# Attention's constants in a load of their own, the first state's du and dBu on VectorE, and new ranks, in a state-space, attention and expert kernel

## The chip, the cores and the metric

One core of a Trainium2 chip. The time is the device time of one execution in microseconds, and less is better. The profiled execution is taken by the hardware profiler; its "span" runs from its first to its last instruction.

## The reference

Everything is float32. `x` is (4, 256, 256), `ctx` is (4, 256, 128): batch, position, feature.

```python
x = x + mamba(ctx, z=layernorm(x))        # state-space layer
x = x + moe(layernorm(x))                 # 8 experts, top 2, projection, rms norm
x = x + xattn(layernorm(x), ctx)          # (x @ softmax(q k^T) over the feature axis)
x = x + lowrank(layernorm(x))             # 8 low-rank maps mixed by a softmax

# mamba, for each batch, 256 channels, 16 states:
xin   = in_proj @ ctx^T;  u = silu(causal_conv4(xin) + conv_b)
dt, B, C = x_proj @ u                     # 8, 16 and 16 rows over positions
delta = softplus(dt_proj @ dt + b);  A = -exp(A_log)
h_n[t] = h_n[t-1] * exp(delta[t] * A_n) + (delta[t] * u[t]) * B_n[t]
y[t]   = sum_n h_n[t] * C_n[t] + D * u[t];   y = y * silu(z)

# xattn, for each batch: q = Wq f + bq, k = Wk f + bk with f = ctx
att = softmax(q k^T);  x_m = x_norm @ att^T
```

## The kernel before

The state-space layer runs once for each of the 4 batches. Channels lie on the 128 partitions in two halves, so one tile of a batch is 128 x 512 (two halves of 256 positions). For each of the 16 states n: ScalarE writes `dA = exp(delta * A_n)` into a PSUM bank (line 619, two instructions), GpSimd writes `dBu = du * B_n` (line 472), VectorE scans the bank in place (line 807), VectorE multiplies by `C_n` (line 820, written `g` in the ranks), and TensorE transposes the product and adds it up in PSUM (line 999, `gT`). `dA`, `dBu` and the product have two buffers each, so state n waits for state n - 2. One scan runs over both halves; the first `delta` of the second half is set to a huge value (`restart`) so that its decay is zero there. When the 16 states are through, VectorE forms the gated product (`gated`, line 827) and GpSimd adds `x` (`x1`, line 481).

Ahead of the states of a batch: TensorE computes the convolution (`xc`), ScalarE and VectorE form `u` (line 764), TensorE multiplies by `x_proj` (`dtBC`), ScalarE copies the result, SP stores the rows of B and C to DRAM (line 390) and loads them back spread over all partitions, in four parts of four states each, B and C apart, 512 KB a load (line 400, `BC`). TensorE computes `dt`, ScalarE its softplus in three steps (abs, exp, log: lines 571, 574, 577), VectorE `delta` (line 768), GpSimd `du = delta * u` and the restart value (lines 457 and 459).

Attention over the context does not depend on any of this. For each batch: TensorE `q` (q and k), ScalarE's bias copies (lines 586 and 587), TensorE `en`, VectorE `amax` (line 796), ScalarE `aexp` (line 592), VectorE `arec`, ScalarE `att`, TensorE and ScalarE `attT`. The rest of the network runs on 8 units of 128 rows (two for each batch): `xn1`, the router, four expert chunks of six matmuls (`expert`, `silu`, `eg`), the sums of the chunks (`esum` on GpSimd), `combT`, `proj`, `yv`, `x2`, `xn2T`, `xm` (attention's result), `x3`, `h1`, `lg2`, `vx`, `avx`, `o`, `xout`. The expert weights are prepared in the kernel: eight pieces are shifted on GpSimd (line 451) and split on VectorE into a rounded part (`experts_hi`, line 786) and a rest (`experts_lo`, line 790).

Constants come in two tables, `early` and `late`. `late` (128 x 3900 floats, 1950 KB) holds attention's WqT, WkT, bq and bk first, then the router, proj, the norms and the last layer's weights.

Each engine walks its own list: a table `WHEN` gives for each piece of work and each batch or unit its rank in that engine's list, and the engine issues the pieces by rank. Engines meet only through semaphores, so a piece that waits holds back all pieces behind it on its engine. The first ranks of before are:

```python
sp:   BC_rows.0 x.0 late.0 BC.0 BC1.0 router_b.0 BC2.0 BC3.0 expert_b.0 BC_rows.1 ...
pool: shift0 shift1 du.0 g_rstd.0 shift2 g_rstd.1 dBu0.0 dBu1.0 dBu2.0 g_rstd.2 dBu3.0 ...
act:  uth.0 dtBC.0 sp_abs.0 sp_exp.0 sp_log.0 dA0.0 zn.0 dA1.0 zth.0 q.0 ...
dve:  u.0 hi0 delta.0 hi1 g_stats.0 g_stats.1 lo0 hi2 lo1 gate.0 g_stats.2 scan0.0 g0.0 amax.0 ...
pe:   xc.0 dtBC.0 dt.0 zT.0 q.0 skip.0 en.0 xc.1 gT0.0 ...
```

Of the kernel before, what the change touches and what calls it, by code (L numbers as in the profile page):

```python
# [28 lines left out]
ALU = mybir.AluOpType  # L29
# [3 lines left out]
P = 128  # L33
B, L, D, C = 4, 256, 256, 128
H = D // P
# [20 lines left out]
         ("Dskip", H), ("A_log", H * DS), ("ident", P)]  # L56
LATE = [("WqT", P), ("WkT", P), ("bq", 1), ("bk", 1), ("router", H * E), ("router_b", E), ("proj", H * D),
# [31 lines left out]
        "att": ((14, 24, 39, 48),), "attT": ((17, 26, 41, 50),), "xn1": ((51, 66, 94, 109, 143, 163, 182, 192),),  # L89
        "xh": ((53, 70, 97, 123, 146, 165, 183, 198),), "gth": ((55, 79, 110, 126, 152, 170, 186, 199),),  # L90
        "silu": ((58, 82, 112, 130, 154, 172, 188, 202), (60, 85, 115, 134, 155, 176, 189, 203), (62, 87, 118, 138,
            158, 178, 193, 208), (65, 92, 120, 141, 161, 181, 195, 209)),
        "combT": ((71, 101, 124, 145, 168, 187, 201, 214),), "yss": ((75, 105, 128, 150, 179, 190, 207, 216),),
        "xn2T": ((77, 113, 137, 160, 184, 194, 213, 219),), "xn3": ((90, 129, 149, 175, 196, 204, 217, 222),),
        "xn3T": ((93, 131, 156, 177, 197, 205, 218, 223),), "h1": ((99, 135, 159, 180, 200, 210, 220, 224),),
        "alpha": ((106, 140, 164, 185, 206, 212, 221, 226),), "avxT": ((119, 148, 169, 191, 211, 215, 225, 227),),
    },
    "dve": {
        "u": ((0, 22, 73, 131),), "experts_hi": ((1,), (3,), (7,), (45,), (46,), (48,), (60,), (72,)),
        "delta": ((2, 43, 109, 156),), "g_stats": ((4, 5, 10, 129),),  # L100
        "experts_lo": ((6,), (8,), (44,), (57,), (67,), (69,), (71,), (75,)), "gate": ((9, 55, 118, 241),),
        "scan": ((11, 59, 124, 195), (14, 64, 133, 201), (17, 74, 137, 204), (19, 77, 139, 214), (23, 84, 143, 219),
# [27 lines left out]
        "logit": ((43, 62, 89, 113, 138, 157, 181, 197),),  # L130
        "expert": ((44, 63, 94, 116, 139, 161, 182, 198), (46, 69, 97, 120, 143, 166, 183, 199), (49, 74, 103, 122,
            148, 170, 187, 204), (52, 78, 106, 128, 150, 174, 188, 205)),
        "combT": ((54, 84, 111, 131, 158, 178, 192, 212), (58, 86, 112, 133, 160, 179, 195, 214)),
# [37 lines left out]
def build(nc, early, late, experts, expert_b, dt_projT, ctxT, x, out):  # L171
    with ExitStack() as stack:
# [31 lines left out]
        eg = eth  # L204
# [217 lines left out]
        def _(pool):  # L422
# [16 lines left out]
            def slot(at):  # L439
# [723 lines left out]
```

## Time and profile before

| | us |
|---|---|
| median of 3 runs | 257.01 |
| lowest and highest | 256.44, 259.94 |
| profiled execution, own time | 255.63 |
| its span | 253.8 |

| engine | busy us | share of the span |
|---|---|---|
| TensorE, matmuls | 209.9 | 83% |
| VectorE | 201.2 | 79% |
| ScalarE | 182.5 | 72% |
| GpSimd | 177.8 | 70% |

DVE, ACT, POOL, PE and PEld in the rows are VectorE, ScalarE, GpSimd, TensorE's matmuls and its weight loads; SPq is the DMA queue of SyncE. In a timeline a row begins with the start and the duration in us, and ends with the idle time of the engine before it and what released it. L12 is line 12 of the kernel. Times count from the span's start.

### The profile page before, as it was taken

The page shows a single profiled execution, that of the slowest core. Times are in us where ns is not written, and L with a number is a line of the kernel's source. Part 1 is how long each engine was busy: PE and PEld are TensorE (multiplying, and loading weights), DVE is VectorE, ACT ScalarE, POOL GpSimd, SP SyncE. Part 2 cuts the span into 40 slices and gives each one's busy share as a digit, 9 for nine tenths or more (in the row PEclk, how much of TensorE's full clock was granted, in tenths as well). Part 3 has the DMA queues.
Part 4 walks back from the last instruction along what each step waited for, and adds up shares of the span by engine and source line. Part 5 has one row for each costly group of instructions (what it writes and reads, how often), then busy time and mean ns, then how long its engine had stood idle before and what let it go on. Part 6 is the DMA issues. An engine that isn't in the chain of part 4 may idle for free.

```text
span 253.8 us, 3943 instructions
## 1 busy us (share of the span) xinstructions
PE 209.9 (83%) x1100; PEld 163.0 (64%) x1100; DVE 201.2 (79%) x386; ACT 182.5 (72%) x426; POOL 177.8 (70%) x243
## 2 busy tenths in 40 slices
PE   8641978457879858978977989999999999999884
PEld 6421856335657546856755778787688688678562
DVE  2226699999999999999999999999999564445421
ACT  2247387697795999699998979869878586783330
POOL 1037689876677988899979988998984775463400
PEclk9955699956999999999997999999999999999999
DMA  7969828009501980006934000000000000000001
GB/s 238 412 251 339 285 68 265 3 8 290 204 4 46 287 336 0 3 0 157 403 134 142 0 3 23 0 0 25 0 0 22 3 0 21 4 1 21 22 3 41
DMA packets 7572, 25.76 MB, mean 102 GB/s; under 512 B 980, under 2 KB 2813, under 8 KB 7037
## 3 DMA queue, kind: packets, MB, share of 16 engines
q1 hardware_dynamic: 7550, 25.51, 28.8%
q8 instruction: 9, 0.15, 0.2%
q14 instruction: 13, 0.11, 0.1%
HBM read 24.33 MB, written 1.18 MB: 101 GB/s over the span
## 4 chain that ended last, share of the span: by engine, by line
DVE 23%; PE 19%; issue 14%; ACT 6%; POOL 5%; DVEq 0%; POOLq 0%; ACTq 0%
DVE dA L807 10%; PE hE L914 6%; DVE hC L820 3%; PE dA L914 3%; PE pB L914 3%; DVE ew_raw L741 3%; PE pA L914 1%; PE pP L914 1%; ACT ew_raw L633 1%; PE pB L1006 1%; ACT dA L619 1%; POOL dBu L472 1%; PE dA L1006 1%; PE pP L1058 1%; PE yT L999 1%
## 5 line engine op out<-in xcount | busy, mean ns | idle before, releaser
L472 POOL TENSOR_TENSOR dBu<-du,Brep 128x512 f32<-128x512 f32 x64 | 82.6, 1299 | 14.8 <-DVE dA L807 12.7
L807 DVE TENSOR_TENSOR_SCAN dA<-dA,dBu 128x512 f32<-128x512 f32 x64 | 77.1, 1216 | 1.7 <-POOL dBu L472 1.7
L619 ACT ACTIVATE dA<-delta,negA_n 128x256 f32<-128x256 f32 x128 | 55.1, 466 | 17.6 <-DVE hC L820 17.4
L999 PE MATMUL yT<-early_sb,hC 128*128 128x128 f32 x256 | 40.1, 287 | 7.7 <-DVE hC L820 7.4
L820 DVE TENSOR_TENSOR hC<-dA,Crep 128x512 f32<-128x512 f32 x64 | 42.6, 675 | 0.4
L999 PEld LDWEIGHTS yT<-early_sb,hC 128*128 128x128 f32 x256 | 31.1, 146 | 16.7 <-DVE hC L820 11.6
L633 ACT ACTIVATE ew_raw<-ew_raw,whalf 128x256 f32<-128x256 f32 x64 | 35.0, 594 | 4.4 <-POOL whalf L508 3.5
L914 PE MATMUL hE<-ew_hi,xh 128*128 128x512 f32 x64 | 29.0, 453 | 1.4 <-DVE ew_raw L741 1.4
L741 DVE TENSOR_TENSOR ew_raw<-hE,ew_raw 128x512 f32<-128x512 f32 x32 | 21.7, 677 | 7.0 <-ACT ew_raw L633 7.0
L914 PE MATMUL hE<-ew_hi,xl 128*128 128x512 f32 x64 | 25.6, 401 | 0.0
L914 PE MATMUL hE<-ew_lo,xh 128*128 128x512 f32 x64 | 25.5, 399 | 0.0
L451 POOL TENSOR_TENSOR ew_raw<-ew_raw,ew_last 128x512 f32<-128x512 f32 x8 | 10.5, 1324 | 14.8 <-DMA ew_last<-experts 14.8
L628 ACT ACTIVATE ew_raw<-hE 128x512 f32<-128x512 f32 x32 | 18.7, 584 | 2.4 <-PE hE L914 2.2
L914 PEld LDWEIGHTS hE<-ew_hi,xh 128*128 128x128 f32 x64 | 12.4, 193 | 4.2 <-DVE ew_raw L741 2.1
L914 PE MATMUL pP<-ctx,early_sb 128*128 128x256 f32 x64 | 14.5, 379 | 0.0
L914 PEld LDWEIGHTS hE<-ew_lo,xh 128*128 128x128 f32 x64 | 12.3, 192 | 2.9
L914 PEld LDWEIGHTS hE<-ew_hi,xl 128*128 128x128 f32 x64 | 12.4, 194 | 2.0 <-issue 0.2
L914 PEld LDWEIGHTS pP<-ctx,early_sb 128*128 128x128 f32 x64 | 12.4, 194 | 1.9
L515 POOL TENSOR_TENSOR ew_raw<-ew_raw 128x512 f32<-128x512 f32 x8 | 10.3, 1286 | 4.3 <-DVE ew_raw L741 4.3
L518 POOL TENSOR_TENSOR ew_raw<-ew_raw 128x512 f32<-128x512 f32 x8 | 10.3, 1292 | 2.4 <-DVE ew_raw L741 2.2
L914 PE MATMUL pB<-late_sb,ew_raw 128*128 128x256 f32 x48 | 11.6, 385 | 0.0
L434 POOL TENSOR_TENSOR brstd<-bmv,neg_half 128x1 f32<-128x1 f32 x8 | 4.8, 599 | 6.8 <-DVE bmv L737 6.6
(176 smaller groups left out, 452.3 us busy)
## 6 DMA issues: line engine op xcount, KB each, us to landing
Brep<-BC_rows SPq DMA_DIRECT2D x16, 512.0 KB, 7.5
Crep<-BC_rows SPq DMA_DIRECT2D x16, 512.0 KB, 8.4
ew_raw<-experts SPq DMA_DIRECT2D x1, 2048.0 KB, 10.5
late_sb<-late SPq DMA_DIRECT2D x1, 1950.0 KB, 9.5
ew_last<-experts SPq DMA_DIRECT2D x1, 1024.0 KB, 12.5
xin<-x SPq DMA_DIRECT2D x1, 1024.0 KB, 5.3
out<-ew_raw SPq DMA_DIRECT2D x8, 128.0 KB, 1.9
early_sb<-early SPq DMA_DIRECT2D x1, 641.0 KB, 4.3
```

The source lines that it names most:

```text
L451: nc.gpsimd.tensor_tensor(expert_piece(ew_raw, k), expert_piece(ew_raw, k), expert_piece(ew_last, k % (PIECES // H)), ALU.subtract).then_i ...
L472: nc.gpsimd.tensor_tensor(dBu[:, n % 2], du[:, b % 2], rows(Brep, b, n).unsqueeze(1).to_broadcast([P, H, L]), ALU.mult).then_inc(dBu_done. ...
L515: nc.gpsimd.tensor_tensor(esum, eg[:, 0], eg[:, 1], ALU.add).then_inc(esum_done.sem, 1)
L518: nc.gpsimd.tensor_tensor(esum, esum, eg[:, c], ALU.add).then_inc(esum_done.sem, 1)
L619: i = fn(halves(dA[n % 2][:, :])[:, h], delta[:, b % 2, h], ACT.Exp, scale=negA_n[:, h * DS + n:h * DS + n + 1])
L628: fn(eth[:, c], hE[(c + 1) % 2][:, :], ACT.Tanh, scale=0.5).then_inc(eth_done.sem, 1)
L633: i = fn(eth[:, c, k * D:(k + 1) * D], eth[:, c, k * D:(k + 1) * D], ACT.Identity, scale=w, bias=w)
L741: v.tensor_tensor(eg[:, c], hE[(c + 1) % 2][:, :], eth[:, c], ALU.mult).then_inc(eg_done.sem, 1)
L807: v.tensor_tensor_scan(out=dA[n % 2][:, :], data0=dA[n % 2][:, :], data1=dBu[:, n % 2].rearrange("p h l -> p (h l)"), initial=0.0, op0=ALU ...
L820: v.tensor_tensor(hC[:, n % 2], halves(dA[n % 2][:, :]), rows(Crep, b, n).unsqueeze(1).to_broadcast([P, H, L]), ALU.mult).then_inc(g_done. ...
L914: return nc.tensor.matmul(out_, lhsT, rhs, start=first, stop=last, **kw)
L999: i = nc.tensor.matmul(halves(yT[:, :])[:, k, h * P:(h + 1) * P], hC[:, n % 2, h, k * P:(k + 1) * P], ident, is_transpose=True, start=Fals ...
```

## The change

Five edits.

1. The first 258 columns of `late` (WqT, WkT, bq, bk; 132 KB) get a load and a semaphore of their own, issued ahead of the experts. The rest of `late` is loaded at rank 4 of SP, behind the first two parts of B and C, where before all of it was at rank 2, ahead of them.
2. TensorE's first `q` waits for the small load; its first `proj` waits for the rest.
3. `du` and the restart value of batch 0 are made by VectorE (`first_du`), and so is `dBu` of state 0 of batch 0 (`first_dBu`). GpSimd keeps all others. Its first `dBu` (state 1) waits for VectorE's.
4. All rank tables are new. In them attention of batch 0 comes earlier: TensorE runs `q` right behind `xc`, and `en` between `dtBC` and `dt`; ScalarE runs `aexp` between `sp_exp` and `sp_log`. On SP, B's and C's third part of batch 0 goes ahead of `router_b`.
5. Behind the opening the order of pieces shifts by a few places nearly everywhere.

The first ranks of the new tables:

```python
sp:   BC_rows.0 x.0 BC.0 BC1.0 late.0 BC2.0 BC_rows.1 BC3.0 BC.1 router_b.0 BC1.1 BC2.1 expert_b.0 ...
pool: shift0 shift1 shift2 g_rstd.0 dBu1.0 shift3 g_rstd.1 dBu2.0 dBu3.0 ...
act:  uth.0 q.0 dtBC.0 sp_abs.0 sp_exp.0 aexp.0 sp_log.0 dA0.0 att.0 zn.0 dA1.0 zth.0 dA2.0 ...
dve:  u.0 amax.0 delta.0 arec.0 hi0 first_du g_stats.0 hi1 first_dBu scan0.0 g_stats.1 g0.0 scan1.0 gate.0 g1.0 g_stats.2 ...
pe:   xc.0 q.0 dtBC.0 en.0 dt.0 attT.0 zT.0 skip.0 gT0.0 ...
```

And around the last scans of batch 3, before and after:

```python
dve before: g13.3 eg.5 xout.2 scan14.3 scan15.3 g14.3 g15.3 eg1.5 yv.4 gated.3 eg2.5 ...
dve after:  g13.3 eg.5 g14.3 xout.2 eg1.5 scan15.3 gate.3 g15.3 eg2.5 gated.3 eg3.5 yv.4 ...
pool before: dBu15.3 b_rstd.3 esum.5 x1.3 esum1.5 m_rstd.6 ...
pool after:  dBu15.3 esum.5 esum1.5 x1.3 ynw.4 m_rstd.6 ...
pe before:  gT15.3 h1.3 expert3.5 lg2.3 vx.3 xn1T.6 combT.5 combT1.5 ...
pe after:   gT15.3 h1.3 proj.4 combT.5 lg2.3 combT1.5 vx.3 xn1T.6 proj.5 ...
```

The code itself, without the tables:

```diff
+ATT = 2 * P + 2
@@ sync
             sp.dma_start(ctx[:, 1:, DC - 1:], ctxT[:, 1:]).then_inc(ctx_in, 16)
+            sp.dma_start(late_sb[:, 0:ATT], late[:, 0:ATT]).then_inc(att_in, 16)
             sp.dma_start(ew_raw[:, :], experts).then_inc(experts_in, 16)
...
                 if at("late") == 0:
-                    sp.dma_start(late_sb[:, :], late).then_inc(late_in, 16)
+                    sp.dma_start(late_sb[:, ATT:], late[:, ATT:]).then_inc(late_in, 16)
@@ gpsimd
                 if (b := at("du")) is not None:
+                    b += 1
                     wait(pool, delta_done, b)
...
                     if (b := at("dBu", n)) is None:
                         continue
+                    if n == 0:
+                        b += 1
...
                     if n == 0:
                         wait(pool, du_done, b)
+                    if n == 1 and b == 0:
+                        wait(pool, dBu_done, b, 1)
@@ vector
+                if at("first_du") == 0:
+                    wait(dve, delta_done, 0)
+                    wait(dve, u_done, 0)
+                    v.tensor_tensor(du[:, 0], delta[:, 0], u[:, :, :], ALU.mult).then_inc(du_done.sem, 1)
+                    wait(dve, du_done, 0)
+                    v.memset(delta[:, 0, 1, 0:1], RESTART).then_inc(restart_set.sem, 1)
+                if at("first_dBu") == 0:
+                    wait(dve, B_in[0][0], 0)
+                    wait(dve, du_done, 0)
+                    v.tensor_tensor(dBu[:, 0], du[:, 0], rows(Brep, 0, 0).unsqueeze(1).to_broadcast([P, H, L]), ALU.mult).then_inc(dBu_done.sem, 1)
@@ tensor
                 if (b := at("q")) is not None:
                     if b == 0:
-                        pe.wait_ge(late_in, 16)
+                        pe.wait_ge(att_in, 16)
...
                 if (j := at("proj")) is not None:
+                    if j == 0:
+                        pe.wait_ge(late_in, 16)
                     wait(pe, combT_done, j)
```

## Rows read from the trace of the kernel before

**Rows 1.** Stretches: length, busy by engine (instructions), TensorE's granted clock, DMA share, GB/s
```profile
0.00:29.56 29.56, 17.28 (x54) 13.24 (x55) 10.49 (x27) 13.01 (x23) 10.16 (x24) 0.73 0.85 311
29.56:187.80 158.24, 132.53 (x731) 103.22 (x730) 156.69 (x267) 131.22 (x308) 136.41 (x164) 0.95 0.29 99
...
205.00:235.00 30.00, 29.90 (x160) 24.11 (x159) 15.01 (x42) 20.84 (x52) 16.84 (x32) 1.00 0.03 10
```

**Rows 2.** Timeline of the opening, up to the first scan
```profile
11.83 0.69 DVE L764 SCALAR_TENSOR_TENSOR u<-uth,uhalf 128x512 f32<-128x512 f32 x1 [4.91 <-ACT uhalf L561]
12.58 1.22 PE L914 MATMUL pP<-u,early_sb 128*40 128x256 f32 x4 [2.47 <-DVE u L764]
...
14.36 2.04 PE L914 MATMUL pP<-dtBC,dtp 41*128 41x256 f32 x4 [0.56 <-ACT dtBC L567]
14.61 0.42 SPq L402 DMA_DIRECT2D xin<-x  x1
15.07 0.43 SPq L404 DMA_DIRECT2D late_sb<-late  x1
...
16.11 0.58 SPq L400 DMA_DIRECT2D Brep<-BC_rows  x1
...
19.67 0.69 DVE L768 SCALAR_TENSOR_TENSOR delta<-pP,sp_abs 128x512 f32<-128x512 f32 x1 [0.85 <-ACT sp_abs L577]
20.28 0.42 DVE L786 CAST ew_hi<-ew_raw 128x512 fp32r<-128x512 f32 x1
...
20.61 0.74 DVE L746 BATCH_NORM_STATS2 lnst<-xin 128x6 f32<-128x256 f32 x2
21.39 0.27 DVE L750 BATCH_NORM_AGGREGATE gmv<-lnst 128x2 f32<-128x9 f32 x2
21.73 0.87 ACT L619 ACTIVATE dA<-delta,negA_n 128x256 f32<-128x256 f32 x2
...
24.24 0.77 DVE L790 TENSOR_TENSOR ew_lo<-ew_raw,ew_hi 128x512 fp32r<-128x512 f32 x1
...
24.50 1.08 POOL L434 TENSOR_TENSOR grstd<-gmv,neg_half 128x2 f32<-128x2 f32 x1
...
28.19 2.49 POOL L472 TENSOR_TENSOR dBu<-du,Brep 128x512 f32<-128x512 f32 x2 [1.88 <-DMA Brep<-BC_rows]
...
29.56 1.23 DVE L807 TENSOR_TENSOR_SCAN dA<-dA,dBu 128x512 f32<-128x512 f32 x1 [1.66 <-POOL dBu L472]
```

**Rows 3.** DMA issues at 14.5 to 15.5 and 16 to 16.6: KB, us to landing
```profile
late_sb<-late SPq DMA_DIRECT2D x1, 1950.0 KB, 9.5
xin<-x SPq DMA_DIRECT2D x1, 1024.0 KB, 5.3
...
Brep<-BC_rows SPq DMA_DIRECT2D x1, 512.0 KB, 12.0
```

**Rows 4.** Timeline, the gated product of batch 3
```profile
195.14 0.69 DVE L827 SCALAR_TENSOR_TENSOR y<-yT,gate 128x512 f32<-128x512 f32 x1
```

**Rows 5.** Chain of waits from 190 us: start, us, what
```profile
196.17 1.26 POOL x L481
...
207.47 2.85 PE hE L914 x12
```

**Rows 6.** A stretch of the opening, columns as in rows 1
```profile
12.60:16.50 3.90, 3.24 (x8) 1.52 (x8) 0.00 (x0) 0.44 (x2) 0.45 (x1) 0.59 0.47 147
```

**Rows 7.** Timeline, attention of batch 0
```profile
28.80 1.82 PE L914 MATMUL hE<-kT,qT 128*128 128x256 f32 x4
...
32.44 0.45 ACT L592 ACTIVATE aexp<-hE,amax 128x256 f32<-128x256 f32 x1
...
33.24 0.19 ACT L592 ACTIVATION_READ_ACCUMULATOR aexp<-hE,amax 128x1 f32 x1
```

**Rows 8.** The tile Brep up to 60 us, seven loads
```profile
DMA to landing us min/median/max: 3.7/7.8/13.6
```

**Rows 9.** Costliest groups: count, then busy us, mean ns, idle before
```profile
L741 DVE TENSOR_TENSOR ew_raw<-hE,ew_raw 128x512 f32<-128x512 f32 x32 | 21.7, 677 | 7.0 <-ACT ew_raw L633 7.0
```

More of the change, by code:

```diff
@@ L65 @@
     "sp": {
-        "BC_rows": ((0, 9, 13, 18),), "x": ((1,),), "late": ((2,),),
-        "BC": ((3, 10, 15, 20), (4, 11, 16, 21), (6, 12, 17, 22), (7, 14, 19, 23)), "router_b": ((5,),),
-        "expert_b": ((8,),), "store": ((24, 25, 26, 27, 28, 29, 30, 31),),
+        "BC_rows": ((0, 6, 13, 19),), "x": ((1,),),
+        "BC": ((2, 8, 15, 20), (3, 10, 16, 21), (5, 11, 17, 22), (7, 14, 18, 24)), "late": ((4,),),
+        "router_b": ((9,),), "expert_b": ((12,),), "store": ((23, 25, 26, 27, 28, 29, 30, 31),),
@@ L69 @@
     },
     "pool": {
-        "experts_shift": ((0,), (1,), (4,), (13,), (16,), (17,), (20,), (23,)), "du": ((2, 27, 53, 80),),
-        "g_rstd": ((3, 5, 9, 69),),
-        "dBu": ((6, 29, 57, 91), (7, 30, 59, 94), (8, 31, 60, 97), (10, 34, 64, 100), (11, 35, 66, 103), (12, 36, 68,
[4 rows of a table removed]
-        "esum": ((43, 63, 85, 99, 117, 127, 140, 145), (45, 67, 87, 101, 118, 129, 141, 148)),
-        "ynw": ((51, 75, 95, 110, 132, 137, 146, 152),), "yrms": ((52, 76, 93, 109, 131, 138, 147, 153),),
-        "a_rstd": ((58, 84, 98, 116, 135, 142, 150, 154),), "b_rstd": ((62, 89, 106, 126, 139, 144, 151, 155),),
+        "experts_shift": ((0,), (1,), (2,), (5,), (13,), (15,), (19,), (23,)), "g_rstd": ((3, 6, 28, 67),),
@@ new lines @@
+        "dBu": ((26, 55, 89), (4, 27, 56, 92), (7, 30, 59, 93), (8, 32, 60, 96), (9, 33, 64, 101), (10, 36, 65, 102),
[3 rows of a table added]
+        "gates": ((34, 53, 71, 91, 109, 121, 133, 144),),
+        "esum": ((39, 62, 78, 98, 115, 125, 137, 146), (42, 63, 80, 100, 117, 126, 138, 148)),
+        "xn1b": ((41, 47, 75, 97, 107, 122, 131, 143),), "ynw": ((48, 70, 86, 106, 128, 132, 142, 150),),
+        "yrms": ((51, 74, 90, 108, 130, 136, 145, 151),), "a_rstd": ((57, 81, 95, 113, 134, 140, 147, 152),),
+        "b_rstd": ((66, 87, 103, 123, 139, 141, 149, 153),),
@@ L81 @@
     },
     "act": {
-        "uth": ((0, 15, 49, 86),), "dtBC": ((1, 20, 56, 88),), "sp_abs": ((2, 28, 67, 95),),
-        "sp_exp": ((3, 32, 72, 100),), "sp_log": ((4, 33, 74, 103),),
[4 rows of a table removed]
[L89 to L96, printed above, removed]
+        "uth": ((0, 18, 48, 84),), "q": ((1, 19, 30, 43),), "dtBC": ((2, 21, 52, 89),), "sp_abs": ((3, 25, 68, 93),),
@@ new lines @@
+        "sp_exp": ((4, 31, 70, 94),), "aexp": ((5, 23, 35, 45),), "sp_log": ((6, 34, 74, 99),),
[3 rows of a table added]
+        "att": ((8, 26, 38, 47),), "zn": ((9, 16, 46, 114),), "zth": ((11, 41, 77, 141),),
+        "attT": ((13, 28, 40, 51),), "xn1": ((50, 64, 91, 119, 140, 164, 183, 195),),
+        "xh": ((53, 71, 97, 121, 143, 167, 184, 198),), "gth": ((55, 78, 102, 127, 151, 170, 187, 200),),
+        "silu": ((57, 81, 106, 132, 154, 173, 189, 204), (59, 85, 109, 134, 157, 174, 190, 207), (62, 87, 111, 137,
+            161, 177, 192, 210), (65, 92, 117, 139, 163, 179, 194, 212)),
@@ L97 @@
+        "combT": ((69, 98, 120, 145, 168, 182, 197, 214),), "yss": ((76, 105, 128, 150, 181, 186, 199, 218),),
+        "xn2T": ((86, 116, 136, 155, 185, 193, 211, 219),), "xn3": ((100, 125, 149, 176, 196, 202, 215, 222),),
+        "xn3T": ((103, 129, 156, 178, 201, 205, 217, 223),), "h1": ((108, 131, 159, 180, 203, 208, 220, 225),),
+        "alpha": ((112, 142, 165, 188, 206, 213, 221, 226),), "avxT": ((122, 148, 171, 191, 209, 216, 224, 227),),
     },
     "dve": {
-        "u": ((0, 22, 73, 131),), "experts_hi": ((1,), (3,), (7,), (45,), (46,), (48,), (60,), (72,)),
@@ L100 @@
-        "delta": ((2, 43, 109, 156),), "g_stats": ((4, 5, 10, 129),),
-        "experts_lo": ((6,), (8,), (44,), (57,), (67,), (69,), (71,), (75,)), "gate": ((9, 55, 118, 241),),
-        "scan": ((11, 59, 124, 195), (14, 64, 133, 201), (17, 74, 137, 204), (19, 77, 139, 214), (23, 84, 143, 219),
[6 rows of a table removed]
-            122, 193, 272)), "amax": ((13, 27, 40, 63),), "arec": ((15, 29, 50, 66),), "router_shift": ((18,),),
-        "split_small": ((34,),), "gated": ((62, 126, 196, 275),),
-        "m_stats": ((65, 80, 134, 147, 211, 237, 277, 280),), "m_mv": ((68, 85, 136, 150, 213, 239, 278, 285),),
@@ L112 @@
-        "xl": ((76, 104, 144, 183, 220, 252, 284, 304),), "top": ((79, 108, 152, 186, 224, 255, 286, 306),),
-        "gap": ((81, 111, 157, 188, 227, 257, 288, 307),), "topf": ((83, 116, 160, 190, 229, 260, 290, 309),),
[3 rows of a table removed]
-        "a_stats": ((113, 163, 199, 238, 287, 303, 320, 334),), "a_mv": ((115, 170, 202, 242, 291, 305, 321, 335),),
-        "x3": ((125, 177, 207, 248, 295, 308, 328, 337),), "b_stats": ((128, 179, 212, 263, 296, 311, 330, 338),),
-        "b_mv": ((130, 181, 215, 265, 298, 313, 331, 339),), "lg2": ((148, 205, 246, 279, 310, 322, 340, 344),),
@@ L120 @@
-        "lmax": ((151, 208, 249, 281, 312, 325, 341, 345),), "avx": ((166, 218, 253, 292, 317, 326, 342, 346),),
-        "lrec": ((192, 230, 262, 289, 323, 329, 343, 348),), "xout": ((194, 233, 268, 301, 327, 336, 347, 349),),
+        "u": ((0, 26, 72, 130),), "amax": ((1, 29, 42, 62),), "delta": ((2, 49, 112, 154),),
+        "arec": ((3, 32, 50, 64),), "experts_hi": ((4,), (7,), (17,), (20,), (61,), (67,), (73,), (75,)),
+        "first_du": ((5,),), "g_stats": ((6, 10, 15, 145),), "first_dBu": ((8,),),
@@ new lines @@
+        "scan": ((9, 59, 126, 198), (12, 63, 129, 204), (16, 74, 137, 210), (19, 85, 140, 215), (22, 86, 146, 222),
[6 rows of a table added]
+            123, 197, 275)), "gate": ((13, 58, 117, 274),),
+        "experts_lo": ((23,), (38,), (44,), (47,), (69,), (71,), (76,), (79,)), "router_shift": ((35,),),
+        "split_small": ((52,),), "gated": ((60, 127, 200, 277),),
+        "m_stats": ((65, 81, 132, 138, 205, 225, 280, 283),), "m_mv": ((68, 83, 134, 162, 208, 231, 282, 285),),
+        "xl": ((77, 105, 147, 183, 220, 257, 287, 307),), "top": ((80, 108, 150, 190, 228, 260, 290, 312),),
@@ new lines @@
+        "gap": ((82, 110, 152, 192, 230, 262, 291, 313),), "topf": ((84, 114, 155, 196, 233, 264, 293, 314),),
[3 rows of a table added]
+        "a_stats": ((121, 169, 199, 237, 286, 300, 316, 336),), "a_mv": ((124, 172, 201, 243, 292, 304, 322, 337),),
+        "x3": ((136, 177, 212, 251, 298, 308, 327, 339),), "b_stats": ((139, 180, 219, 261, 299, 309, 328, 340),),
+        "b_mv": ((143, 184, 221, 266, 302, 310, 329, 342),), "lg2": ((165, 209, 249, 281, 317, 326, 341, 346),),
+        "lmax": ((168, 211, 253, 288, 319, 330, 343, 347),), "avx": ((173, 218, 256, 294, 320, 332, 344, 348),),
@@ L122 @@
+        "lrec": ((182, 234, 259, 301, 323, 333, 345, 350),), "xout": ((191, 238, 271, 306, 324, 338, 349, 351),),
     },
     "pe": {
[6 rows of a table removed]
[L130 to L133, printed above, removed]
[5 rows of a table removed]
[6 rows of a table added]
+        "expert": ((44, 63, 88, 115, 138, 163, 183, 198), (46, 67, 90, 122, 143, 164, 184, 203), (49, 73, 97, 124,
+            149, 168, 187, 204), (52, 78, 101, 128, 153, 169, 188, 208)),
@@ L139 @@
+        "combT": ((54, 83, 107, 133, 157, 175, 192, 213), (57, 85, 108, 134, 159, 177, 193, 214)),
[5 rows of a table added]
     },
@@ L327, in build @@
             sem(n) for n in ("first_in", "early_in", "late_in", "ctx0_in", "ctx_in", "x_in", "dtp_in"))
+        att_in = sem("att_in")
         experts_in, expert_b_in, router_last_in, router_b_in = (sem(n) for n in ("experts_in", "expert_b_in", "router_last_in", "router_b_in"))
```

54 rows, old and new, of the table WHEN are left out of this document.

## The prediction

> **What bounds the kernel now.** I read the busy time by stretches first. From the first scan at 29.56 us to 187.8 us VectorE is busy 156.69 of 158.24 us; from 205 to 235 us TensorE is busy 29.90 of 30.00 [rows 1]. So there are three parts: an opening that waits, a long middle in which VectorE sets the pace, and a tail that TensorE sets. Then the timeline of the opening. It shows the chain to the first scan: x_proj, dt, the softplus on ScalarE, delta, du, dBu; and GpSimd's first dBu standing until 28.19 us because its row of B is not there [rows 2]. The DMA issues say why: B's first part leaves at 16.11 us and lands 12.0 us later, at 28.1. Ahead of it are x, landed at 14.61 + 5.3 = 19.9, and the late constants, landed at 15.07 + 9.5 = 24.6 [rows 2, 3]. Last the end of the middle: the gated product of batch 3 starts at 195.14 us [rows 4], and in the chain of waits behind it the longest links are matmuls, 2.85 us in one piece [rows 5].
>
> **The measure.** Where VectorE never rests, an earlier start is worth only the idle time that it removes. VectorE is busy 10.49 of the first 29.56 us [rows 1], so idle for 19.07. What counts is the idle time before the first scan afterwards, and the VectorE work added before the last gated product.
>
> **Step 1, attention's constants alone.** 128 x 258 floats are 132 KB; at the opening's 311 GB/s [rows 1] they hold back experts and all behind by 0.4 us. They go right behind the contexts, ahead of 3 MB of experts, so I let them land by 10 us (estimate), when xc ends; q then fits into TensorE's pause up to 12.58 [rows 2]. If they landed after 12.58, x_proj would stand behind q, and each microsecond would cost one.
>
> **Step 2, attention of batch 0 inside the softplus chain.** ScalarE's copies of q and k are two 256-column writes, under 1 us as dA's pair (0.87 [rows 2]), done while x_proj runs to 13.80. But TensorE now runs en between x_proj and dt. At 12.6 to 16.5 us its clock is mostly at the lower of its two levels, 1.2 GHz (granted share 0.59 of 2.4 GHz [rows 6]), where en takes 1.82 us [rows 7]. dt starts at 15.6 instead of 14.36 and, at 2.04 us, ends at 17.65 instead of 16.40: 1.25 us late. VectorE's amax (0.68) fits in at 15.6. ScalarE has aexp between exp and log, 33.24 + 0.19 - 32.44 = 1.0 us [rows 7]. So delta starts 1.25 + 1.0 = 2.25 us later, at 19.67 + 2.25 = 21.9, and ends at 22.6. I count no table load more: aexp takes the function of the exp before it. The other bound is a TensorE at 2.4 GHz here: en and dt halve and save 1.93 us.
>
> **Step 3, du and dBu of state 0 on VectorE.** The trace shows neither on VectorE. Nearest are u (0.69 us) and the experts' subtraction (0.77), of the same shape with two operands in SBUF [rows 2]. I take 0.69 for each, u being the commoner case; bounds are 0.6 and 1.25, one of GpSimd's dBu. VectorE then does: delta to 22.6, arec 0.16, a cast 0.42, du 0.69, a memset of one column 0.1, two statistics 0.74 and aggregation 0.27, a cast 0.42, dBu 0.69. That ends at 26.1; with a few hand-overs the first scan starts at **26.3**, 3.3 us earlier. Beside it, hidden: table load and first dA, which in before end 2.24 us after delta (21.73 + 0.87 - 20.36 [rows 2]), so at 24.9; and GpSimd's second dBu (1.25) during the first scan (1.23).
>
> **Step 4, late behind two parts of B and C.** B's first part came 28.1 - 24.6 = 3.5 us after late landed. Behind x alone that is 19.9 + 0.4 + 3.5 = 23.8 us, before VectorE wants it at 25.4. Bounds: 16.11 + 3.7 = 19.8 by the quickest landing, and 7.8, the median, behind x: 28.1 [rows 8]. Late is next asked for by router_shift (now behind scan 8 of batch 0) and by unit 0's proj, both far behind; I let it land near 32. SP now passes the third part of B and C ahead of router_b, so nothing of batch 0 is behind that wait. router_b at rank 9 holds batch 1's second part until router_shift; batch 1's state 4 is wanted some 20 us later.
>
> **Step 5, what VectorE has to do.** Up to 26.3 us it has been busy 2.36 (opening memset, conv weights, small constants) + 0.69 u + 0.68 amax + 0.69 delta + 0.16 + 0.84 casts + 0.69 + 0.1 + 1.01 + 0.69 = 7.9 us. Idle is 26.3 - 7.9 = 18.4: only **0.67 us less** than 19.07. The rest of the 3.3 us is work put off: a cast, two subtractions, two pairs of statistics and a gate, some 4.5 us, against 0.84 of amax and arec done early. By the ranks, VectorE has du, dBu and eg 2 of unit 5 more ahead of the last gated product, and yv of unit 4 less: 0.69 + 0.1 + 0.69 + 0.68 [rows 9] - 0.4 (yv estimated from two 256-column statistics at 0.74) = **1.76 us more**. GpSimd is spared 2.6 us; it is busy 136.41 of the middle's 158.24 us [rows 1], so that is worth nothing.
>
> **Step 6, the tail.** Behind the last transposes of batch 3 TensorE no longer owes expert chunk 3 of unit 5 (12 matmuls 2.85 [rows 5], six 1.42) but still owes unit 4's proj (four matmuls of 256 columns, as en, at twice its clock 0.91): **0.51 us less**. On GpSimd the x1 of batch 3 now stands behind both sums of unit 5. It starts at 196.17 in before [rows 5], 1.0 us after the gated product does, and would by the new order start about as long behind it; I cost it at nothing, at most 1.3.
>
> Sum: -0.67 + 1.76 - 0.51 = +0.6 us, on the own time of 255.63: 256.2 (span 254.4). The median of the runs shown is 257.01, 1.4 above that own time, so I say **257.6**.
>
> The Trainium skill (SBUF — State Buffer, Who interferes with whom) speaks against Step 3: a VectorE instruction with two SBUF inputs and a GpSimd instruction that reads SBUF shut each other out. Rows agree in kind: the subtraction at 24.24 took 0.77 us, and GpSimd's g_rstd of two columns beside it 1.08 [rows 2]. By the rule du or dBu could stand up to 0.7 us behind g_rstd, and the sum would be +1.2.
>
> **The rivals.**
> - *TensorE keeps 2.4 GHz through en and dt.* The share of 0.59 says that the clock fell some 0.7 us into that stretch [rows 6]; q now fills 0.9 us of the pause ahead of it. If it stays up, the first scan comes at 24.4, provided B lands by 23.5, and idle falls by 1.9 more: 255.7. Against: most of the pause stays. The Trainium skill (TensorE: Matmul & The Clock Gate, Part 1) ties the clock to how busy the array has lately been, which points this way.
> - *The head start reaches the end.* If the 4.5 us put off fell into gaps, all 3.3 us would remain on the median: 253.7. Against: the whole middle has 1.55 us of gaps [rows 1], and the new ranks still hold that work ahead of the last scan.
> - *The rows of B set the start again: slower.* This decides from a landing at 25.4 us on. With 28.1 (Step 4) the first scan is at 28.8 and idle grows by 2.5: 260.1. For: a landing of B took 13.6 us [rows 8]. Against: that one had over 3 MB ahead.
> - *Stalls of the new order in middle or tail*, at no one place: the old order leaves 1.55 us on VectorE and 0.1 on TensorE in their stretches [rows 1], so a new one can hardly gain but can lose 2 to 5: 259.5 to 262.5.
>
> **How the numbers follow.** Forecast 0.45, 2.4 GHz 0.2, head start kept 0.1, late rows 0.08, stalls 0.13, beyond both ends 0.04. The range runs from the head start kept, 253.7, to 260.5, past the late rows and into the stalls; it leaves out about 0.15. Some 2%, 5.1 us, is what a measurement here can tell from no change. Faster needs below 251.9, more than any case gives: 0.05. Slower needs above 262.1, the end of the stalls: 0.09. Within: 0.86.
>
> **What would show it.** Step 2: dt ends near 17.7 and delta starts near 21.9, with a granted share near 0.5 at 13 to 17 us. Step 3: du and dBu on VectorE near 0.69 each, first scan near 26.3. Step 4: B's first part lands before 25.4, late near 32. Step 5: VectorE busy about 7.9 us up to the first scan, the last gated product near 196.2. Step 6: TensorE without gaps from about 197 to 235. A first scan well away from 26.3, VectorE waits of over 4 us in the middle, or gaps of TensorE behind 200 us would make the prediction wrong.

## The result, and the profile after

| | before | changed |
|---|---|---|
| median of 18 runs, us | 256.23 | 253.86 |
| lowest and highest | 253.94, 259.94 | 253.09, 255.95 |
| profiled execution, own time and span | 255.63, 253.8 | 254.88, 252.9 |

The ratio of the times is 0.9943, with a 95% interval of 0.9917 to 0.9970: the changed kernel is faster by 0.6%, some 1.5 us. I had forecast 0.6 us more, not less. The time is inside the range of 253.7 to 260.5, at its lowest edge. The range stood on a median of 257.01 for before, which is 256.23 here with more runs; compared by the ratio, the time answers to 257.01 * 0.9943 = 255.5 on the forecast's scale.

The stretches of both kernels, cut at the first scan and at the gated product of batch 3 (length; then busy time with instruction counts of TensorE's matmuls, weight loads, VectorE, ScalarE, GpSimd; granted clock; DMA share; GB/s). Before, beside the row of its opening in [rows 1]:

```profile
29.56:195.14 165.58, 139.53 (x771) 109.11 (x770) 164.03 (x281) 137.16 (x321) 140.37 (x170) 0.96 0.28 96
195.14:253.80 58.66, 53.05 (x278) 40.64 (x276) 26.65 (x79) 32.36 (x83) 27.32 (x51) 1.00 0.04 12
```

The changed kernel, and last its stretch that answers to [rows 6]:

```profile
0.00:23.02 23.02, 12.29 (x44) 8.94 (x44) 7.10 (x20) 11.22 (x22) 5.26 (x16) 0.90 0.88 319
23.02:194.37 171.35, 145.56 (x782) 113.96 (x783) 168.59 (x290) 141.04 (x325) 143.15 (x176) 0.93 0.29 103
194.37:252.90 58.53, 53.41 (x276) 40.02 (x274) 26.31 (x79) 31.39 (x80) 26.18 (x50) 1.00 0.04 12
12.60:16.50 3.90, 2.47 (x10) 1.35 (x8) 0.69 (x1) 1.74 (x4) 0.34 (x1) 1.00 0.76 248
```

The first scan starts at 23.02 us, not at the forecast 26.3 and 6.5 us ahead of before. VectorE's idle time ahead of it is 23.02 - 7.10 = 15.92 instead of 19.07. Its work up to the gated product is 7.10 + 168.59 = 175.69 instead of 10.49 + 164.03 = 174.52. Between first scan and gated product it idles 2.76 instead of 1.55. So the gated product moves by -3.15 + 1.17 + 1.21 = -0.77 us, from 195.14 to 194.37, and the rest is as long as before, 58.53 to 58.66.

This is the account of one execution, and one of the longer ones: 12 of the 18 took 253.09 to 254.04 us, this one 254.88. The second profile of the changed kernel, further down, has its gated product at 192.43.

The last row says where the largest part of the 3.3 us between the forecast first scan and the measured one comes from: the granted clock is 1.00 at 12.6 to 16.5 us, where it was 0.59. The timeline of the opening (start, duration, engine, line, operation; idle time ahead and its cause), against [rows 2] and [rows 7]:

```profile
5.73 3.69 PE L932 MATMUL pP<-ctx,early_sb 128*128 128x256 f32 x16
...
9.26 1.03 PE L932 MATMUL hE<-ctx,late_sb 128*128 128x256 f32 x4
...
11.89 1.06 PE L932 MATMUL pP<-u,early_sb 128*40 128x256 f32 x4 [1.60 <-DVE u L772]
12.88 1.13 PE L932 MATMUL hE<-kT,qT 128*128 128x256 f32 x4
...
13.94 1.13 PE L932 MATMUL pP<-dtBC,dtp 41*128 41x256 f32 x4
...
19.24 0.69 DVE L776 SCALAR_TENSOR_TENSOR delta<-pP,sp_abs 128x512 f32<-128x512 f32 x1 [4.51 <-ACT sp_abs L585]
...
20.25 0.68 DVE L780 TENSOR_TENSOR du<-delta,u 128x512 f32<-128x512 f32 x1
...
22.10 0.79 POOL L437 TENSOR_TENSOR grstd<-gmv,neg_half 128x2 f32<-128x2 f32 x1 [2.22 <-DVE gmv L758]
...
22.23 0.69 DVE L786 TENSOR_TENSOR dBu<-du,Brep 128x512 f32<-128x512 f32 x1
...
23.02 1.23 DVE L825 TENSOR_TENSOR_SCAN dA<-dA,dBu 128x512 f32<-128x512 f32 x1
```

q runs at 9.26 to 10.29 in TensorE's pause, en takes 1.13 us and dt 1.13 instead of 1.82 and 2.04. dt ends at 15.07 where I had 17.65, 2.6 us earlier: en and dt are 1.60 us shorter and x_proj 0.16 (1.06 us, in before 1.22), and x_proj started 0.7 us earlier (11.89, in before 12.58), because xc itself did. Delta starts at 19.24 where I had 21.9. du and dBu take 0.68 and 0.69 us, as forecast; the way from delta's start to the first scan is 3.8 us, 0.6 less than I had.

### The profile page after: what moved, and what is told of

It reads as the page before. It is cut to its first block and busy times, and to the rows that moved or that the text cites. A ratio compares the mean times of both kernels' runs of the same rounds, so it can differ in the third digit from the quotient of the medians.

```text
span 252.9 us, 3945 instructions
## 1 busy us (share of the span) xinstructions
PE 211.3 (84%) x1100; PEld 162.9 (64%) x1100; DVE 202.0 (80%) x389; ACT 183.7 (73%) x426; POOL 174.6 (69%) x240
## 5 line engine op out<-in xcount | busy, mean ns | idle before, releaser
L1017 PE MATMUL yT<-early_sb,hC 128*128 128x128 f32 x256 | 41.5, 296 | 8.7 <-DVE hC L838 8.5
L1017 PEld LDWEIGHTS yT<-early_sb,hC 128*128 128x128 f32 x256 | 32.0, 151 | 18.6 <-DVE hC L838 13.4
L932 PE MATMUL pP<-ctx,early_sb 128*128 128x256 f32 x64 | 14.5, 380 | 0.0
L938 PE MATMUL hE<-early_sb,aexp 128*128 128x128 f32 x16 | 3.5, 360 | 8.2 <-ACT aexp L606 8.2
## 6 DMA issues: line engine op xcount, KB each, us to landing
late_sb<-late SPq DMA_DIRECT2D x1, 1821.0 KB, 11.6
```

The source lines that it names most:

```text
L932: return nc.tensor.matmul(out_, lhsT, rhs, start=first, stop=last, **kw)
L1017: i = nc.tensor.matmul(halves(yT[:, :])[:, k, h * P:(h + 1) * P], hC[:, n % 2, h, k * P:(k + 1) * P], ident, is_transpose=True, start=Fals ...
```

## Experiments

Each is compared with the kernel before on the same chip. What the profiles show is gathered in the table behind them. "Ranks" are written as lists, as in the section on the change.

**Loads alone.** The kernel before with the first two edits; du and dBu stay on GpSimd, and all other ranks are old.

```diff
-sp: BC_rows.0 x.0 late.0 BC.0 BC1.0 router_b.0 ...      # late whole
+sp: BC_rows.0 x.0 BC.0 BC1.0 late.0 router_b.0 ...      # late from column 258
```

> The kernel before with the two load edits alone: attention's constants ahead of the experts, late behind the first two parts of B and C; all other ranks and GpSimd's du and dBu as before. Clock theory (the changed kernel gains because TensorE keeps 2.4 GHz through the opening, so that delta comes early): the first dBu waits for rows 1.9 us less, the first scan comes near 27.7 us, ratio to before about 0.993 to 0.995. Load theory (early rows of B are the whole gain): the same ratio as the changed kernel, 0.994, and nothing left for the clock. Order theory (the new ranks in the middle and tail gain it): ratio 1.00.

Ratio 0.9965 (0.9937 to 0.9993). The first scan comes at 27.83; the clock share at 12.6 to 16.5 is 0.59 and delta starts at 19.67, both as before. The loads alone give about half of the gain, by the rows of B. That is no proof against the load theory by the time alone, whose interval holds 0.994; the next ones decide. The profiled execution, 255.67 us where the median is 254.23, shows little of the gain: VectorE idles 1.56 us less ahead of the first scan and 1.63 more behind it.

**The pause fed with idle matmuls, in the kernel before.**

```diff
+                    if b == 0:
+                        for _ in range(6):
+                            mm(pB[:, 0:L], warm[:, 0:P], warm, True, True)   # right behind xc
```

> The kernel before with six more idle matmuls on TensorE right behind xc of batch 0 (1.4 us at 2.4 GHz), in the pause in which it waited for u. They compute nothing that is used. Clock theory: the granted share at 12.6 to 16.5 us rises from 0.59 to near 1.00, dt takes 1.1 us instead of 2.0 and delta starts 0.9 to 1.3 us earlier than 19.67, near 18.6; the first scan stays at 29.5, since the rows of B land at 28.1, and so does the time: ratio 1.00. If the clock does not hang on what fills the pause: share 0.6 and delta at 19.7.

```profile
12.60:16.50 3.90, 1.91 (x8) 0.90 (x6) 0.00 (x0) 1.72 (x4) 0.00 (x0) 0.96 0.60 180
```

The stretch of that kernel: share 0.96, dt in 1.10 us. Ratio 0.9995 (0.9958 to 1.0032). The added matmuls took 2.75 us, not the expected 1.4, and filled the whole pause. So the clock hangs on what fills the pause, and alone it brings nothing while B's rows land late. Delta did not come earlier as I had expected: its log was ready at 18.3, but VectorE stood in a hi cast until 20.1. Of this more below.

**q and en behind dt, in the changed kernel.**

```diff
-pe:  xc.0 q.0 dtBC.0 en.0 dt.0 attT.0 ...
+pe:  xc.0 dtBC.0 dt.0 q.0 en.0 attT.0 ...
-act: uth.0 q.0 dtBC.0 sp_abs.0 sp_exp.0 aexp.0 sp_log.0 dA0.0 ...
+act: uth.0 dtBC.0 sp_abs.0 sp_exp.0 q.0 sp_log.0 dA0.0 aexp.0 ...
-dve: u.0 amax.0 delta.0 arec.0 ... scan0.0
+dve: u.0 delta.0 amax.0 ... scan0.0 arec.0
```

> The changed kernel with q and en of batch 0 behind dt on TensorE, the copies of q behind sp_exp, aexp behind the first dA, amax behind delta and arec behind the first scan: the pause ahead of x_proj is empty again. Clock theory: share at 12.6 to 16.5 near 0.6, dt 2.0 us, yet delta near 19.0, because en and aexp are out of the chain; time within 0.5 us of the changed kernel. If the clock was no effect of q: share 1.00 and delta near 17.5.

```profile
12.60:16.50 3.90, 3.34 (x9) 1.57 (x8) 0.00 (x0) 0.44 (x2) 0.00 (x0) 0.55 0.59 181
```

The share falls to 0.55, dt takes 2.04 us again and the first scan comes at 25.56. Ratio 1.0063 (1.0015 to 1.0111), 3 us above the changed kernel. The clock part of the expectation holds; the time does not. I had put ScalarE's two copies of q ahead of the log, and they waited for q at the slow clock: 0.74 idle and 0.84 of work that I had not counted. So this kernel empties the pause, but by its time it does not tell what the clock alone is worth.

**en alone behind dt.** As the one above, but q stays behind xc on TensorE and behind uth on ScalarE.

> The changed kernel with q still behind xc, but en behind dt, aexp behind the first dA, amax behind delta and arec behind the first scan. Clock theory: share 1.00, dt ends near 14.6, delta starts near 17.7, VectorE then fills up to the landing of B (20.3) and first_dBu ends near 22.2: first scan 22.3 instead of 23.0, end 0.5 us earlier than the changed kernel, ratio 0.992 to before. If B's rows or GpSimd hold it: first scan 23.0 and no change.

Ratio 1.0023 (0.9987 to 1.0058). Share 1.00, the log ends at 18.30 and delta starts at 18.33, 0.9 us earlier than in the changed kernel. But this time B took 6.4 us to land, at 22.90, and first_dBu waited 0.54 us for it: first scan at 23.75. The cast behind delta took 0.89 us instead of 0.40 beside GpSimd's last shift. A shorter chain has nothing to gain behind these rows.

**Late first again, in the changed kernel.**

```diff
-sp: BC_rows.0 x.0 BC.0 BC1.0 late.0 BC2.0 ...
+sp: BC_rows.0 x.0 late.0 BC.0 BC1.0 BC2.0 ...
```

> The changed kernel with the big late load back ahead of the rows of B and C on SP. Idle-time theory (what counts is VectorE's idle time ahead of the first scan): B lands near 28 us, first_dBu and with it all of VectorE waits for it, first scan near 28.9 instead of 23.0, and the end comes 5.5 to 6 us later: ratio about 1.017 to before. Order theory: the rest of the ranks carries the gain, ratio 0.995 to 1.00.

```profile
26.46 0.69 DVE L821 TENSOR_TENSOR dBu<-du,Brep 128x512 f32<-128x512 f32 x1 [3.50 <-DMA Brep<-BC_rows]
```

VectorE waits 3.50 us for the rows; first scan 27.26, last gated product 199.35, ratio 1.0132 (1.0083 to 1.0181). The idle-time theory names place and sign; the size is smaller, as B landed near 26, not 28. Of the 4.98 us by which the gated product is later than in the changed kernel, 3.58 are idle time ahead of the first scan, 0.27 behind it, and 1.13 are work, which the theory had left alone. The new order of the rest carries no gain by itself.

**du and dBu of state 0 on GpSimd again, in the changed kernel.**

```diff
-dve:  u.0 amax.0 delta.0 arec.0 hi0 first_du g_stats.0 hi1 first_dBu scan0.0 ...
+dve:  u.0 amax.0 delta.0 arec.0 hi0 g_stats.0 hi1 scan0.0 ...
-pool: shift0 shift1 shift2 g_rstd.0 dBu1.0 ...
+pool: shift0 shift1 shift2 du.0 dBu0.0 g_rstd.0 dBu1.0 ...
```

> The changed kernel with du and dBu of state 0 back on GpSimd, ahead of its first g_rstd. Idle-time theory: GpSimd has the rows by 20.3 and ends dBu near 22.6, the first scan comes near 22.7 us; VectorE is spared 1.4 us of work but idles 1.1 more, so the end is 0.3 us earlier than the changed kernel or the same: ratio 0.993 to before. If moving du and dBu to VectorE is what gains: 0.997 to 1.00.

Ratio 1.0041 (1.0014 to 1.0068), 2.5 us above the changed kernel: the expectation missed. The first two scans:

```profile
23.06 1.23 DVE L843 TENSOR_TENSOR_SCAN dA<-dA,dBu 128x512 f32<-128x512 f32 x1 [1.24 <-POOL dBu L508]
...
26.21 1.23 DVE L843 TENSOR_TENSOR_SCAN dA<-dA,dBu 128x512 f32<-128x512 f32 x1 [0.33 <-ACT dA L655]
```

The first scan comes at 23.06, 0.4 later than expected, after 1.24 us of waiting for GpSimd's dBu of state 0. That much idle time was expected. What was not: GpSimd's first g_rstd now stands behind du and dBu and starts at 22.91 instead of 22.10, ScalarE's zn waits 1.13 us for what follows from it, the second dA stands behind zn, and the second scan waits 0.33 for that. Later, at 40.5 and 43.6 us, two products wait 0.53 and 1.16 us for TensorE; why TensorE was late there is not shown. I had looked at the first scan alone. VectorE's own busy time did not fall by 1.4 either (table), for a reason that comes below.

**The new opening with the old rest.** Changed kernel; each engine's list is the new one up to skip.0 (TensorE), zth.0, g_stats.2, dBu2.0 and BC2.0, and behind it the old one without those pieces.

> The changed kernel's opening on every engine (up to the third scan of batch 0), and behind it the ranks of the kernel before. Opening theory: idle time of VectorE up to the first scan falls by 3.1 us, work grows by 1.4, and the old rest idles 1.5: the end comes 1.7 us earlier than before, ratio 0.993 to 0.994. Order theory: the gain is in the new ranks of the rest, ratio 1.00 or above.

Ratio 0.9962 (0.9935 to 0.9989): the opening alone brings what the whole change brings, within the intervals.

**The same with du and dBu on GpSimd.** The edit above, in this kernel.

> The changed kernel's opening with the old ranks behind it, and with du and dBu of state 0 on GpSimd, ahead of its first g_rstd. By the sum of work and idle time: VectorE idles 1.1 us more ahead of the first scan and has 1.4 us less to do, the end is the same within 0.5 us. By what the same step did in the changed kernel's own ranks (2.3 us later, from idle time in the middle and from stretched VectorE instructions): ratio 1.00 to 1.005.

Ratio 0.9969 (0.9931 to 1.0006). In the profile VectorE has 2.4 us less to do and idles 4.9 more: 2.1 ahead of the first scan, where it waits 1.23 for GpSimd's dBu and where delta was already 1.0 later for reasons ahead of the edit (xc started at 6.45 instead of 5.73), and 2.8 behind it, where amax of a later batch waits 2.0 for TensorE. By the times it is no slower than the kernel above. That VectorE must make du and dBu is not shown in general; in the changed kernel's own ranks it is.

**The hi casts in VectorE's wait,** in the kernel with the old rest.

```diff
-dve: u.0 amax.0 delta.0 arec.0 hi0 first_du g_stats.0 hi1 first_dBu ...
+dve: u.0 amax.0 hi0 hi1 delta.0 arec.0 first_du g_stats.0 first_dBu ...
```

> The changed kernel's opening with the old ranks behind it, and with the two hi casts ahead of delta, in VectorE's wait for the softplus (from amax to 19.2 us it waits 4.5 us; the shifted pieces are there at 17.4 and 18.6). Idle-time theory: 0.8 us of work moves into idle time, the first scan comes near 22.3 us, set by the first dA at 22.2, and the end 0.6 to 0.8 us earlier than the same kernel without it: last gated product near 192.6, ratio 0.990 to 0.994. Rival: another chain (GpSimd's second dBu, the second dA) already sets the second scan, so the idle time only moves behind the first scan: ratio as without it, 0.996.

Ratio 0.9986 (0.9942 to 1.0030): no gain. The timeline says why:

```profile
16.29 3.89 POOL L489 TENSOR_TENSOR ew_raw<-ew_raw,ew_last 128x512 f32<-128x512 f32 x3 [15.04 <-DMA ew_last<-experts]
17.59 2.87 DVE L839 CAST ew_hi<-ew_raw 128x512 fp32r<-128x512 f32 x2 [2.68 <-POOL ew_raw L489]
20.38 0.68 DVE L811 SCALAR_TENSOR_TENSOR delta<-pP,sp_abs 128x512 f32<-128x512 f32 x1
```

Two casts of 0.4 us took 2.87 beside GpSimd's shifts, and delta waited for them.

**The same casts with GpSimd still,** in the changed kernel: the casts ahead of delta, and shift2 behind dBu1 on GpSimd.

> The changed kernel with the two hi casts of the opening ahead of delta, and GpSimd's third shift moved behind its second dBu, so that GpSimd is still while they run. With the third shift in its old place the two casts took 2.87 us together and delta came 1.1 us late. Exclusion theory (a cast waits for a whole GpSimd instruction): both casts start behind the second shift, near 18.7, and take 0.4 us each; delta starts near 19.5, first scan near 22.7, and the time is that of the changed kernel or 0.4 us less: ratio 0.993 to 0.996. If the casts are slow in this place for another reason: 1.4 us each, delta near 21, first scan near 24, ratio near 1.00.

```profile
15.95 2.49 POOL L489 TENSOR_TENSOR ew_raw<-ew_raw,ew_last 128x512 f32<-128x512 f32 x2 [14.71 <-DMA ew_last<-experts]
...
17.25 1.80 DVE L839 CAST ew_hi<-ew_raw 128x512 fp32r<-128x512 f32 x2 [2.10 <-POOL ew_raw L489]
```

The first cast was issued while the second shift ran, and ends 0.2 us behind it; the second, with GpSimd still, took the usual 0.4: 1.80 for both instead of 2.87. This bears out the exclusion. The time did not follow, 0.9995 (0.9954 to 1.0036). In the profile B landed at 22.9 again and first_dBu waited 0.77 us for it; but that execution, 254.34 us, is among the shorter ones, and what made the median 256.05 no profile shows.

**B ahead of x,** in the kernel with the old rest: en behind dt, aexp and dA1 behind dA0, one cast ahead of delta, the first statistics behind the first scan, GpSimd's dBu1 ahead of its first g_rstd, x's load behind B's and C's first part, and a few smaller shifts.

> The changed kernel's opening with the old ranks behind it, and a shorter chain to the first scan: en behind dt, aexp behind the first dA, one hi cast ahead of delta, the first statistics behind the first scan, and x's load behind the first part of B and C. Idle-time theory: delta starts near 17.7, first dA ends near 20.7, B lands near 20.5, first scan near 21.4; VectorE's idle time ahead of it falls by 0.5 to 1 us against the opening of the changed kernel, ratio 0.990 to 0.994. Rival: the statistics and the gate that now come late leave VectorE idle behind the first scan, and nothing is gained: ratio 0.996 or more.

```profile
DVE lnst L789 <- DMA xin<-x: 1.6, 1, 1.6
DVE lnst L789 <- POOL gshift L475: 1.4, 1, 1.4
```

Ratio 1.0103 (1.0037 to 1.0169). The first scan is the earliest of all, 22.32, and the end one of the latest: the statistics wait for x and for GpSimd right behind the first scan. The rival that I had written down holds.

**The changed kernel again,** for its spread.

> The changed kernel once more, as the mark for the three beside it on the same chip. Ratio to before 0.991 to 0.997; first scan near 23.0 us, last gated product near 194.4, and 58.5 us from there to the end.

Ratio 0.9955 (0.9916 to 0.9993), which agrees with 0.9943. Its profile is 2.0 us shorter than the first one.

All of them, from the stretches of each profile as above; idle is length less busy:

| kernel | first scan | idle ahead of it | VectorE work to the gated product | idle behind the first scan | gated product | from there to the end | ratio |
|---|---|---|---|---|---|---|---|
| before | 29.56 | 19.07 | 174.52 | 1.55 | 195.14 | 58.66 | 1 |
| changed | 23.02 | 15.92 | 175.69 | 2.76 | 194.37 | 58.53 | 0.9943 |
| changed, again | 23.14 | 15.99 | 175.49 | 0.95 | 192.43 | 58.47 | 0.9955 |
| loads alone | 27.83 | 17.51 | 174.26 | 3.18 | 194.95 | 58.75 | 0.9965 |
| pause fed | 29.22 | 18.83 | 174.46 | 1.55 | 194.84 | 58.66 | 0.9995 |
| q and en behind dt | 25.56 | 18.62 | 175.99 | 3.32 | 197.93 | 58.57 | 1.0063 |
| en behind dt | 23.75 | 16.24 | 175.98 | 2.21 | 194.43 | 58.57 | 1.0023 |
| late first | 27.26 | 19.50 | 176.82 | 3.03 | 199.35 | 58.55 | 1.0132 |
| GpSimd du, dBu | 23.06 | 17.06 | 175.87 | 3.72 | 196.65 | 58.65 | 1.0041 |
| old rest | 23.23 | 15.93 | 175.98 | 1.35 | 193.26 | 58.64 | 0.9962 |
| old rest, GpSimd | 24.02 | 18.05 | 173.59 | 4.17 | 195.81 | 58.69 | 0.9969 |
| casts in the wait | 23.55 | 14.26 | 176.92 | 3.01 | 194.19 | 58.71 | 0.9986 |
| casts, GpSimd still | 23.72 | 15.29 | 177.06 | 1.46 | 193.81 | 58.49 | 0.9995 |
| B ahead of x | 22.32 | 15.22 | 176.27 | 5.18 | 196.67 | 58.73 | 1.0103 |

The last stretch is 58.5 to 58.75 us in every kernel. The time is decided ahead of it, by idle time plus work of VectorE. One profile is one execution, and its sum can be 2 us from the next one's; a verdict stands on the ratio.

## Why the prediction was wrong

**What bounds it, and the measure.** Right. 6.5 us of head start at the first scan became 0.77 at the gated product, 2.71 in the second profile. Work put off is not gained, and no kernel here gained in the tail.

**Step 1.** Right: the small load landed at 2.92 + 5.7 = 8.6 us, and q ran ahead of u.

**Step 2 is the step that failed.** I had two bounds for TensorE's clock, 1.2 and 2.4 GHz, 1.93 us apart, and took the slow one because before shows it there, and because most of the pause would stay. But before shows it behind an empty pause, and the change fills that pause. With the pause filled by q, or by matmuls that compute nothing, the share is 0.96 to 1.00; emptied again, 0.55. The 2.4 GHz case was among my rivals, with 0.2, at 255.7, 1.3 us below the 257.01 of before; the measured ratio makes it 1.5 us. Its row, a share of 0.59 in 3.9 us, already said that the clock fell only some 0.7 us behind the pause. Delta came 2.66 us before the forecast; some 1.8 us of that are the shorter matmuls. Another 0.7 us is the start of xc: the six warming matmuls took 5.48 us in before's profile and 4.68 in this one, and xc started at 5.73 to 6.45 in kernels that are alike up to there but for the small load. No step held that.

What the clock alone is worth in the time is worked out from idle time, not measured: the kernel with the fed pause still had late rows of B, and the kernel with the emptied pause changed more than the pause. The loads alone with a fed pause would have told; that was not run.

The Trainium skill (TensorE: Matmul & The Clock Gate, Part 1) ties the clock to how busy the array has lately been, which I had named for this rival and given too little weight. It pointed the right way; the fed and the emptied pause agree with it (0.96 and 0.55).

**Step 3.** Right in the size of du and dBu, 0.68 and 0.69. The first scan at 26.3 was 3.3 us too late: 2.7 by Step 2 and the start of xc, and 0.6 by this step, which added up instructions whose starts overlap by some 0.1 us each. From delta's start to the scan I had 4.4 us, measured 3.8.

**Step 4.** Right, and on the safe side: B landed at 16.21 + 4.1 = 20.3, late at 18.02 + 11.6 = 29.6. In two kernels with the same loads it was 22.9, still inside my bounds of 19.8 and 28.1, but late enough to hold up first_dBu there.

**Step 5.** Idle time: forecast -0.67, measured -3.15. The 2.5 us between them are, to within 0.2, the 2.66 us by which delta came earlier, with 0.7 of it from xc's start; Step 3 had the way from delta to the scan too long, and this step had VectorE's work ahead of the scan too large (7.9, measured 7.10); in the idle time the two cancel. Work: forecast +1.76, measured +1.17. Part of the gap is the overlap of starts, some 0.1 us each, which I had not taken off. Beside that, larger terms that no step held stand against each other; they are in the last section. Gaps behind the first scan: I let them stay at 1.55; they came out at 2.76 and 0.95 in two profiles of one kernel.

**Step 6.** Forecast -0.51, measured -0.13 and -0.19. By the ranks the matmuls are as I counted them, but TensorE's busy time in this stretch did not fall: 53.05 us in before, 53.41 in the changed kernel. Why is not shown. Too large a term, with no effect on the sign.

**The rivals.** The head start did not reach the end; that the median, 253.86, lies beside this rival's 253.7 is a coincidence. The late rows were not there, but set the start in the kernel with late first, where the idle time that the measure counts is 3.6 of the 5.0 us that they cost. The exclusion of the Trainium skill (SBUF — State Buffer, Who interferes with whom), weighed in Step 3, did not touch du, as GpSimd was idle from 19.9 to 22.1 us. dBu did meet it: it started at 22.23, 0.13 us behind GpSimd's g_rstd (22.10 to 22.89), and still took 0.69 us, so in this row nothing was shut out. Elsewhere rows agree with the rule, as the last section shows. The change stayed within 2%, to which the forecast gave 0.86.

## What to carry to other kernels

Where one engine is never idle, count its idle time ahead of that stretch and its work inside it; the start of the stretch says little, and what is moved out of the opening must be done later. When a change puts work into a pause of TensorE, take the clock behind that pause as open, and give both levels their own sum and chance, because the row from before describes the empty pause. Before filling a wait of VectorE, look at what GpSimd runs at that moment.

## What was not expected of the hardware

**VectorE instructions stretched past the end of a GpSimd one.** In the changed kernel, u of a later batch:

```profile
68.83 1.26 POOL L480 TENSOR_TENSOR dBu<-du,Brep 128x512 f32<-128x512 f32 x1
68.94 1.70 DVE L772 SCALAR_TENSOR_TENSOR u<-uth,uhalf 128x512 f32<-128x512 f32 x1 [0.20 <-PE yT L932]
```

GpSimd's dBu ends at 70.09, u at 70.64, 0.55 us later; alone u takes 0.69. Started 0.1 us behind, it paid 1.0 us. The split's subtraction shows the same in the kernel with du and dBu on GpSimd, 0.1 us behind a dBu:

```profile
74.84 1.30 POOL L508 TENSOR_TENSOR dBu<-du,Brep 128x512 f32<-128x512 f32 x1 [2.17 <-DVE dA L843]
74.95 1.74 DVE L826 TENSOR_TENSOR ew_lo<-ew_raw,ew_hi 128x512 fp32r<-128x512 f32 x1
```

This is part of why VectorE's work hardly fell there: 1.0 us went into this one instruction, and the small subtractions `gap` took 0.9 more in all than in the changed kernel. The scans (one operand in PSUM) keep their 1.22 us beside GpSimd.

Which instructions are hit hangs on the ranks. Up to the gated product, for u and the eight hi casts, before and then changed (busy us, mean ns):

```profile
L764 DVE SCALAR_TENSOR_TENSOR u<-uth,uhalf 128x512 f32<-128x512 f32 x4 | 2.8, 690 | 4.9 <-ACT uhalf L561 4.9
L786 DVE CAST ew_hi<-ew_raw 128x512 fp32r<-128x512 f32 x8 | 4.3, 547 | 4.8 <-POOL ew_raw L451 4.8
```

```profile
L772 DVE SCALAR_TENSOR_TENSOR u<-uth,uhalf 128x512 f32<-128x512 f32 x4 | 4.5, 1128 | 4.6 <-ACT uhalf L569 4.4 <-PE yT L932 0.2
L804 DVE CAST ew_hi<-ew_raw 128x512 fp32r<-128x512 f32 x8 | 3.3, 409 | 0.0
```

u lost 1.75 us and the hi casts won 1.1. Of three smaller groups, six `gap` took 0.7 us more, six casts of the router's indices 0.9 less and the router's hi cast 0.7 less. In sum it comes to about nothing: the change did not make VectorE's work longer this way, it moved the places.

**Dips of the clock in the middle, and longer executions.** Two profiles of the changed kernel, the first and the second one:

```profile
90.00:100.00 10.00, 7.40 (x37) 6.12 (x38) 10.00 (x19) 8.31 (x17) 7.49 (x8) 0.85 0.18 59
...
120.00:130.00 10.00, 8.63 (x52) 6.80 (x51) 8.89 (x17) 9.72 (x21) 7.84 (x14) 0.95 0.41 163
```

```profile
120.00:130.00 10.00, 8.28 (x49) 6.38 (x48) 10.00 (x20) 9.34 (x22) 8.64 (x15) 1.00 0.33 133
```

In the first the share is 0.85 to 0.98 from 90 to 130 us and VectorE idles 1.7 us there; in the second it is 1.00 and VectorE idles 0.04. The lowest share, 0.85, stands where VectorE never rests, so a dip does not cost at once. The other executions point the same way: of the changed kernel's 18, the twelve with a mean granted clock of 0.958 or 0.959 took 253.09 to 254.04 us, five with 0.946 or 0.953 took 254.81 to 255.95; but one with 0.960 took 255.52. That the dips cause the idle time is argued from these rows, not tried.
